# Starting state-space scans from the constant 1, with the carried state folded into the first decay

## The diff under test

All scans of chunks that carry a state start from the constant 1. The recurrence's first step is a0 * h0 + b0, so the product a0 * h0 stands in the decays' first column instead of a0. Once for each half chunk, ScalarE makes the a0 of 16 units from the first (or, backward, last) column of dt (`edge_decay`, two Exp of 128 x 16), and GpSimd multiplies them by `state` (`carry`, one product of 128 x 32). For each of the 64 decay tiles of a chunk ScalarE copies one column of that result into the tile, and its Exp then makes the other 511 columns. The opening chunks stay as they were.

```diff
--- before.py
+++ after.py
@@ -64,6 +64,8 @@
 A_UNITS = tuple(A_FIRST + A_STEP * i for i in range(NA))
 B_UNITS = tuple(k for k in range(NU) if k not in A_UNITS)
 NBU, NDG, DIAG = len(B_UNITS), 2, T + 1
+AT_A0 = (60, 20)
+EDGE_S = (31, 13)
 D_UNITS = tuple(k for k in range(NU) if k not in P_UNITS)
 ND, NP = len(D_UNITS), len(P_UNITS)
 ACT_LAG, DVE_LAG = 3, 2
@@ -120,6 +122,11 @@
 
         return isinstance(self.c, int) and self.c == 0
 
+    def carried(self):
+
+        n = self.number()
+        return n - min(n, BATCH) - min(max(n - NCH, 0), BATCH)
+
     def at(self, per_chunk, off):
 
         return self.c * (BATCH * per_chunk) + (per_chunk * (NCH * self.ps + self.d) + off)
@@ -199,7 +206,7 @@
     "w1_in", "w2_in", "yf_in", "yb_in", "jn_in", "jx_in", "join", "ln2",
     "w_in", "w_out", "init", "go", "x_in", "ln", "fill0", "fill1", "drain0", "drain1", "halo", "xi", "z",
     "sp_exp", "sp_ln", "dt_done", "u_ready", "b_st", "b_in0", "b_in1", "c_in0", "c_in1", "da", "dbx", "scan", "save",
-    "c_fill", "d_zero", "d_init", "d_st", "d_in0", "d_in1", "a_fill", "weigh_d", "weigh_p", "turned", "skip", "y_turned", "y_evac",
+    "c_fill", "a0", "edge", "d_zero", "d_init", "d_st", "d_in0", "d_in1", "a_fill", "weigh_d", "weigh_p", "turned", "skip", "y_turned", "y_evac",
     "y_out", "xn_in", "xn_out",
 ]
 
@@ -395,6 +402,7 @@
         odd_sum = sb("odd_sum", [1, 1])
         dbB = sb("dbB", [P, T])
         Ct = sb("Ct", [P, BATCH, TS, 2 * DS])
+        edge = sb("edge", [P, NU, 2])
         Bs = sb("Bs", [P, 2, BP, T])
         Cs = sb("Cs", [P, 2, T])
         dBx = sb("dBx", [P, NDBX, 2, T])
@@ -409,6 +417,13 @@
 
         def flip(ch):
             return slice(None, None, -1) if rev(ch) else slice(None)
+
+        def edge_col(ch):
+            return T - 1 if rev(ch) else 0
+
+        def carries(ch, k):
+
+            return has(ch, k) and not ch.go(k).opens()
 
         def has(ch, k):
 
@@ -1150,6 +1165,16 @@
                     ins = act.activation(xn[:, s, :], xy[:, s, :], ACT.Identity, scale=mv[:, s, 3:4], bias=mv[:, s, 5:6])
                 ins.then_inc(S["ln"], 1)
 
+            def edge_decay(ch, half):
+
+                q, t = ch.batch, edge_col(ch)
+                act.wait_ge(S["dt_done"], ch.at(2, half + 1))
+                for m in (2 * half, 2 * half + 1):
+                    col = COL_A + m * DS
+                    ins = act.activation(edge[:, half * DS:(half + 1) * DS, m - 2 * half], cols[:, ch.ps, col:col + DS],
+                                         ACT.Exp, scale=dt[q][:, m, t:t + 1])
+                ins.then_inc(S["a0"], 1)
+
             def decay(ch, k):
 
                 j, m = divmod(k, 2)
@@ -1158,7 +1183,10 @@
                     if ch.first() and half == 0:
                         act.wait_ge(S["a_cols"], 3)
                         act.sem_inc(S["go"], 1)
-                    act.wait_ge(S["dt_done"], ch.at(2, half + 1))
+                    if ch.opens():
+                        act.wait_ge(S["dt_done"], ch.at(2, half + 1))
+                    else:
+                        act.wait_ge(S["edge"], 2 * ch.carried() + half + 1)
                 if j in A_UNITS:
 
                     if m == 0:
@@ -1167,10 +1195,14 @@
                 else:
                     wait(act, S["scan"], ch.at(STEPS, k - NDA + 1))
                     out = DA[ch.at(STEPS, k) % NDA][:, :]
-                m += 2 * half
-                col = COL_A + m * DS + s
-                act.activation(out, dt[ch.batch][:, m, :], ACT.Exp, scale=cols[:, ch.ps, col:col + 1]
-                               ).then_inc(S["da"], 1)
+                col = COL_A + (m + 2 * half) * DS + s
+                src = dt[ch.batch][:, m + 2 * half, :]
+                if not ch.opens():
+                    t = edge_col(ch)
+                    act.copy(out[:, t:t + 1], edge[:, j, m:m + 1])
+                    inner = slice(0, T - 1) if rev(ch) else slice(1, T)
+                    out, src = out[:, inner], src[:, inner]
+                act.activation(out, src, ACT.Exp, scale=cols[:, ch.ps, col:col + 1]).then_inc(S["da"], 1)
 
             def keep_uT(ch, k):
                 for m in range(2):
@@ -1211,6 +1243,10 @@
             def body(ch):
                 for k in range(STEPS):
                     decay(ch, k)
+                    if k == AT_A0[1] and carries(ch, 0):
+                        edge_decay(ch, 1)
+                    if k == AT_A0[0] and carries(ch, 1):
+                        edge_decay(ch.go(1), 0)
                     if ch.number() == NCH - 2 and 0 <= k - DIAG_AT < KI * DCONV:
                         second_diag(k - DIAG_AT)
                     if ch.first() and k % 2 == 0 and k // 2 < len(copies):
@@ -1295,6 +1331,13 @@
                 pool.wait_ge(S["sp_ln"], ch.at(2, half + 1))
                 pool.tensor_tensor(dt[q][:, m, :], dt[q][:, m, :], u[q][:, m, :], ALU.add).then_inc(S["dt_done"], 1)
 
+            def carry(ch, half):
+
+                units = slice(half * DS, (half + 1) * DS)
+                pool.wait_ge(S["a0"], 2 * ch.carried() + half + 1)
+                pool.tensor_tensor(edge[:, units, :], edge[:, units, :], state[:, ch.batch, units, :], ALU.mult
+                                   ).then_inc(S["edge"], 1)
+
             def make_u(ch, half):
                 q = ch.batch
                 m = slice(2 * half, 2 * half + 2)
@@ -1347,6 +1390,10 @@
                         norm(ch.go(2))
                     if k == U_S[0] and has(ch, 1):
                         make_u(ch.go(1), 0)
+                    if k == EDGE_S[1] and carries(ch, 0):
+                        carry(ch, 1)
+                    if k == EDGE_S[0] and carries(ch, 1):
+                        carry(ch.go(1), 0)
 
             def prologue(ch):
                 pool.memset(ident[:, :], 0.0).then_inc(S["const"], 1)
@@ -1415,7 +1462,7 @@
                     dve.wait_ge(S["p_sum"], 2 * NPIECE)
                     dve.sem_inc(S["go"], 1)
                 dve.wait_ge(S["da"], ch.at(STEPS, i + 1))
-                initial = 0.0 if ch.opens() else state[:, q, k, m:m + 1]
+                initial = 0.0 if ch.opens() else 1.0
                 o, da = h[:, k % NH, m, flip(ch)], DA[ch.at(STEPS, i) % NDA][:, flip(ch)]
                 if k in A_UNITS:
                     dve.wait_ge(S["a_fill"], ch.at(2 * NA, 2 * A_UNITS.index(k) + m + 1))
```

## The computation

```python
dA = jnp.exp(dt[..., None] * A)                       # decays
dBx = (dt * xi)[..., None] * Bm[:, :, None, :]        # what enters
def step(h, inp):
    a, bx, c = inp
    h = a * h + bx
    return (h, jnp.einsum('bds,bs->bd', h, c))
h0 = jnp.zeros((Bb, D_INNER, D_STATE), x.dtype)
_, ys = jax.lax.scan(step, h0, (dA, dBx, Cm))         # over L = 4096
```

## Baseline

| | before |
|---|---|
| median of 3 runs | 4694.71 us (4694.35 to 4695.56) |
| the profiled execution, its own time | 4689.58 us |
| its span | 4687.8 us |
| busy PE / PEld | 95% / 72% |
| busy DVE / ACT / POOL | 83% / 66% / 71% |
| 1792 scans with a state operand | 2180.3 us |
| 256 scans from a constant 0 | in chunks 0, 1, 16 and 17 (216 from a bank, 40 from SBUF) |

### One profiled run, no edit

How to read it: one execution, slowest core, us unless ns; L and a number is a source line. 1 busy time by engine, 2 the same in 40 slices (tenths; PEclk the granted TensorE clock), 3 DMA queues, 4 the chain that set the end, 5 groups by cost and what they waited for, 6 DMA issues and landing times. The chain is left out here.

```text
span 4687.8 us, 67113 instructions
## 1 busy us (share of the span) xinstructions
PE 4460.8 (95%) x24932; PEld 3380.9 (72%) x24932; DVE 3888.0 (83%) x4136; ACT 3108.7 (66%) x5163; POOL 3311.2 (71%) x1543
## 2 busy tenths in 40 slices
PE   8999999999999999999999999999899999999999
PEld 3676666666666666767666676766688888888888
DVE  6999999999999999999999999999854545444442
ACT  6777777777777777777777777777444444444443
POOL 5999999999999999999999999999710000000000
PEclk9999999999999999999999999999899999999999
DMA  8545544445554544454444445445410101010100
GB/s 300 171 136 152 141 143 138 140 137 141 146 146 139 153 132 136 138 142 144 140 134 133 140 130 149 139 134 157 159 68 29 40 23 37 32 37 32 37 23 10
DMA packets 297737, 545.77 MB, mean 116 GB/s; under 512 B 101889, under 2 KB 186625, under 8 KB 262785
## 3 DMA queue, kind: packets, MB, share of 16 engines
q1 hardware_dynamic: 296512, 529.91, 38.4%
q10 hardware_dynamic: 896, 11.54, 0.7%
HBM read 502.77 MB, written 50.14 MB: 118 GB/s over the span
## 5 line engine op out<-in xcount | busy, mean ns | idle before, releaser
L1425 DVE TENSOR_TENSOR_SCAN m_h<-bank,m_state,m_dBx 128x512 f32<-128x512 f32 x1512 | 1838.2, 1268 | 28.1 <-ACT bank L1172 27.3
L889 PEld LDWEIGHTS bank<-ident,m_h 128*128 128x128 f32 x8192 | 972.0, 143 | 529.3 <-issue 370.5
L889 PE MATMUL bank<-ident,m_h 128*128 128x128 f32 x8192 | 1209.0, 277 | 74.2 <-DVE m_h L1433 61.8
L1320 POOL TENSOR_TENSOR m_dBx<-u,m_Bs 128x1024 f32<-128x1024 f32 x432 | 1017.3, 2378 | 1.5 <-DMA m_Bs<-b_dram 0.8
L1320 POOL TENSOR_TENSOR m_dBx<-m_u,m_Bs 128x1024 f32<-128x1024 f32 x432 | 1016.8, 2377 | 0.0
L1331 POOL TENSOR_TENSOR m_h<-m_h,m_Cs 128x1024 f32<-128x1024 f32 x384 | 909.6, 2369 | 55.9 <-ACT m_state L1104 55.2
L1433 DVE TENSOR_TENSOR m_h<-m_h,bank 128x1024 f32<-128x1024 f32 x640 | 769.5, 1202 | 16.4 <-PE bank L871 14.0
L1172 ACT ACTIVATE bank<-m_dt,cols 128x512 f32<-128x512 f32 x864 | 585.9, 689 | 210.5 <-DVE m_h L1425 207.6
L1172 ACT ACTIVATE bank<-dt,cols 128x512 f32<-128x512 f32 x864 | 585.3, 688 | 187.9 <-DVE m_h L1425 184.8
L304 POOL TENSOR_TENSOR mvj<-mvj,norm_c 128x4 f32<-128x4 f32 x16 | 16.5, 1034 | 971.7 <-DVE mvj L265 971.7
L871 PEld LDWEIGHTS bank<-ident,m_Ct 128*128 128x128 f32 x2560 | 303.2, 138 | 344.8 <-issue 189.6
(11 more groups left out here) (186 smaller groups left out, 5824.1 us busy)
## 6 DMA issues: line engine op xcount, KB each, us to landing
m_Bs<-b_dram SPq DMA_DIRECT2D x256, 1024.0 KB, 5.6
m_Cs<-c_dram SPq DMA_DIRECT2D x384, 256.0 KB, 3.6
m_dg<-d_dram SPq DMA_DIRECT2D x160, 256.0 KB, 3.9
xx<-in_x SPq DMA_DIRECT2D x16, 512.0 KB, 5.8
xn_dram<-xx SPq DMA_DIRECT2D x16, 512.0 KB, 3.2
yb_dram<-m_ysb SPq DMA_DIRECT2D x16, 512.0 KB, 3.3
xx<-xn_dram SPq DMA_DIRECT2D x16, 512.0 KB, 3.8
x_dram<-m_ysb SPq DMA_DIRECT2D x16, 512.0 KB, 3.3
```

The source lines that it names most:

```text
L889: mm = pe.matmul(YB[b][:, o:o + P], h[:, k % NH, m, tok:tok + P], ident[:, :], start=(s == 0 and o == 0), stop=False, is_transpose=True, s ...
L1320: pool.tensor_tensor(dBx[:, dbx_ring(ch, k) % NDBX, :, :], u[ch.batch][:, m, :], Bs[:, k // BP % 2, k % BP, :].unsqueeze(1).broadcast_to(( ...
L1425: dve.tensor_tensor_scan(o, decays, share, initial, ALU.mult, ALU.add).then_inc(S["scan"], 1)
```

## Timing with the edit

Run time stayed within half a per cent, down by 0.18%.

| | before | after |
|---|---|---|
| median (20 runs each, side by side) | 4692.27 us (4689.23 to 4696.37) | 4683.9 us (4682.08 to 4685.65) |
| ratio after / before, 95% interval | | 0.9982 (0.9976 to 0.9988) |
| span of the profiled execution | 4687.8 us | 4681.6 us |
| VectorE (DVE) busy | 3888.0 us | 3800.5 us |
| ScalarE (ACT) busy | 3108.7 us | 3279.4 us |

8.4 us faster. VectorE is busy 87.5 us less, ten times that gain, and ScalarE 170.7 us more.

The account below looks back on a forecast made before the run. The prediction took GpSimd and VectorE to share the limit, with GpSimd the bound once scans are quicker. 17 us gained minus 15 for products gave 2, plus a few for VectorE's slack: 4690 us, between 4650 and 4730.

Parts of the forecast that it names:

- band of no change: Whole kernel time within 0.2% of the time before, given a chance of 0.35.
- Step 1: In the 28 carried chunks GpSimd and VectorE share the limit, busy 198.01 and 198.83 us of 202 (two chunks).
- Step 2: VectorE's scans without the state operand in the 28 carried chunks gain about 0.6 us a chunk, 17 us in all.
- Step 3: Two small products a carried chunk on GpSimd, 0.27 us each, cost 0.5 us a chunk, or 15 us.
- Step 4: 64 one-column copies a carried chunk add 6 to 12 us to ScalarE's 77, which still fits in 101.
- The prediction's own way to a slower kernel: Copies delay ScalarE's decays, GpSimd waits another 1 us a chunk: about 4718 us; chance of over 0.2% slower 0.32.

## Afterwards

### Why the prediction was right on the time and wrong on its parts

The prediction was 4690 us, practically no change, with 2 us and a little more gained; measured were 4683.9 us, 8.4 us (0.18%) faster, inside its range and inside its band of no change. But three of the four terms of its sum were wrong, and their errors cancelled.

**The main cause.** VectorE sets the pace of the scan part of the kernel before, in which it is busy 98.6% of the time. The constant start took 87.5 us off its busy time, and 77 us of this came back as waits of VectorE: before the scans it sat idle 110.7 us instead of 40.3, before its weighing by C 22.8 instead of 16.4. -87.5 + 70.4 + 6.4 = -10.7 us, against 8.4 us measured. The gain went to two places. The constant start alone makes the kernel 29.1 us faster, and not 90, because ScalarE and TensorE, with unchanged work, could not always deliver at the quicker pace (VectorE's waits for them tell so). The change's own column copies and small Exps on ScalarE, ahead of every carried decay, then cost 20.5 us; the product on GpSimd costs nothing measurable. Most of the waits stand in one place: twice a chunk ScalarE turns from the decays to two other activations between two table loads for some 4.6 us, and VectorE, with three tiles of lead at most, runs out of decays. VectorE's waits right behind these are 35.4 us before, 59.0 with the constant start alone and 77.7 in the change. No run moved this work of ScalarE, so what it would give back isn't measured.

The same ledger on VectorE, read from each profile, comes within 3 us of the differences of the medians. "Idle" is VectorE's idle time before all scans and before all weighings by C; a chunk is the median length of the carried chunks of each pass. "ScalarE's part alone" makes and copies the first columns, but keeps the state operand in the scans and has no product; "GpSimd relieved" leaves out half of its product dt * x, "ScalarE relieved" all but 16 of 512 columns of its scaling of x by D. The ledger shows where the time lies and proves no cause; against the spans of the same profiled executions it is up to 4.5 us off (the change: -10.7 against -6.2).

| kernel | busy | idle: scans | idle: weighing | sum, against before | measured | chunk, backward / forward |
|---|---|---|---|---|---|---|
| before | 3888.0 | 40.3 | 16.4 | | | 103.2 / 102.1 |
| constant start alone | 3798.4 | 82.5 | 33.0 | -30.8 | -29.1 | 102.3 / 101.2 |
| ScalarE's part alone | 3891.4 | 71.5 | 9.1 | +27.3 | +26.5 | 104.3 / 102.7 |
| its four Exps without the copies | 3888.5 | 43.8 | 15.9 | +3.5 | +4.4 | 103.3 / 102.1 |
| the change without GpSimd's product | 3800.2 | 112.4 | 22.7 | -9.4 | -8.5 | 103.3 / 101.7 |
| the change | 3800.5 | 110.7 | 22.8 | -10.7 | -8.4 | 103.3 / 101.7 |
| before, GpSimd relieved | 3887.7 | 41.4 | 16.2 | +0.6 | -2.3 | 103.2 / 102.1 |
| the change, GpSimd relieved | 3799.3 | 111.1 | 24.8 | -9.5 | -8.0 | 103.3 / 101.7 |
| the change, ScalarE relieved | 3801.8 | 105.6 | 22.8 | -14.5 | -12.1 | 102.8 / 101.7 |

**Step 1, "GpSimd shares the limit": wrong.** It rested on busy shares of 98% on both engines. With half of GpSimd's product dt * x left out, 69 us in all, the kernel before took 4689.03 us against 4691.28, within the uncertainty (0.9984 to 1.0003), and the changed kernel stayed at 0.9982; chunks kept their length in both. GpSimd's only notable wait, for the copies of the last columns, grew from 49.7 to 112.4 us in the kernel before: it had been held by VectorE all along. In the changed kernel GpSimd is even the busier of the two (98.7% of the carried chunks' time against 95.8%) and still doesn't set the pace. The Trainium skill, in "Perfetto Trace Analysis", section "Identifying Performance Opportunities", says to take the engine with the highest occupancy as the one to optimize first, and then to look at what blocks it in its gaps. In the trace of the kernel before this agrees: the first half names VectorE, though by 198.83 us against 198.01 of 202 only, and the second bears it out, as GpSimd's gaps ended with work that VectorE releases and VectorE's gaps were few and short.

**Step 2, "the quicker scans are worth 17 us": too small.** With the constant start alone, 29.1 us came through; on top of ScalarE's part it was 35 us (4717.94 to 4682.85), and this part of the sum should have been 29. The 17 us came from GpSimd's idle time in the opening chunks, whose scans already started from a constant. As GpSimd is not the bound, its idle time measured nothing. VectorE's full saving would have been wrong too: with the constant start alone, of 89.6 us of busy time two thirds turned into waits, for ScalarE from 38.2 to 77.0 us and for TensorE's spread of C from 14.0 to 28.5 us. The trace of the kernel before had the price, in the length of its chunks. The forward pass's opening chunks (16 and 17, scans from a constant) last 101.2 us each and the carried ones behind them 102.1. This is 0.9 us a chunk, or 25 us over 28 chunks, and with the constant start alone the carried chunks became 0.9 us shorter in both passes. In that kernel GpSimd is busy 99% of the carried chunks' time, and no run relieved it there. But the opening chunks, with scans from a constant too, kept their 101.2 us when it was relieved in the kernel before. TensorE, busy for 94 to 95% of a carried chunk, was relieved in no run.

**Step 3, "GpSimd's products cost 15 us": wrong by its premise.** Their length was right (267 ns, estimated 0.27 us), but they lie off the path: without them the kernel was 8.5 us faster than before, with them 8.4, and the chunks have the same length.

**Step 4, "ScalarE's copies fit in its idle time": wrong, and the largest miss.** The 0.09 us that a copy holds up the next activation was right. ScalarE was busy only 154.47 of 202 us and I took the rest as room. Its part alone made the kernel 26.5 us slower, of which the four small Exps a chunk are about 4 and the copies about 22; with the quick scans in place it cost 20.5 us (4662.31 to 4682.85). ScalarE runs at most three decay tiles ahead, and between them it evacuates banks and makes other activations, so its idle time lies where it waits for a bank to come free and not where VectorE waits for it. VectorE waits where ScalarE has just spent 4.6 us on other activations and table loads. About an eighth of its added busy time (20.5 of 175.7 us) reached the measured time. How much of that is the copies' load and how much their place in front of each decay stays open: with 47 us of other work (the scaling of x by D) taken off ScalarE in the changed kernel the backward chunks became 0.5 us shorter and the forward ones not at all, and the gain in time, 3.7 us, is within the uncertainty of the two ratios. The prediction's own way to a slower kernel had the decays come late, as they did, but let GpSimd pay for it; GpSimd's waits for the state copies fell, from 49.7 to 35.6 us between 280 and 3300 us, and VectorE paid.

The sum in measured terms: -29.1 (scans) + 20.5 (ScalarE's part) + 0.1 (products) = -8.5 us, against -8.4 measured. The prediction's -17 + 15 + 0 came near it by chance.

### What to carry to other kernels

Where a part of the kernel already runs in the way that a change proposes, compare its length with that of the rest and not its engines' idle times: 101.2 against 102.1 us a chunk gave the worth of the quick scans. When two engines are both 98% busy, ask what ends the short waits of each: the one whose waits end with the other's work is a follower, and shortening it changes nothing. Idle share is no measure of room on an engine that feeds the bound through a short ring; look for the places where it turns to other work for longer than the ring lasts, and count what it adds ahead of each tile. Here an eighth of it came back as waits of the bound engine. And a saving on the bound engine should be discounted for the suppliers that must keep up: here a third of it came through with nothing added.

### What the runs showed of the hardware

The state operand of a scan costs VectorE about 0.06 us. Timeline of the kernel before (start, duration; x2 is two scans back to back), then of the kernel after:

```profile
1951.05 2.45 DVE L1425 TENSOR_TENSOR_SCAN m_h<-bank,m_state,m_dBx 128x512 f32<-128x512 f32 x2
1953.42 0.67 DVE L1402 TENSOR_TENSOR m_z<-bank,m_z 128x512 f32<-128x512 f32 x1
```

```profile
1951.68 2.33 DVE L1472 TENSOR_TENSOR_SCAN m_h<-bank,m_dBx 128x512 f32<-128x512 f32 x2
1953.92 0.66 DVE L1449 TENSOR_TENSOR m_z<-bank,m_z 128x512 f32<-128x512 f32 x1
```

From the start of a pair to the next instruction's it is 2.37 us with the operand and 2.24 without, 0.065 us a scan. Over all scans that the next instruction follows without idle time it is a little less: 1181 ns from start to start with the operand (mean of 1744, kernel before) and 1123 without (1826, after), 58 ns. Over 1792 scans this would be 104 us, but VectorE's busy time fell by 87.5, or 49 ns a scan. Instructions back to back overlap by some 0.08 us (a pair lasts 2.45 us and the next starts at 2.37), and where VectorE waits this overlap is lost; that this makes up the whole difference is not shown.

A small copy on ScalarE lasts 0.19 us but holds up the next instruction by 0.09. The Trainium skill, "Perfetto Trace Analysis", section "Optimizing Scalar/DVE Operations", gives about 93 ns of overhead a ScalarE instruction on SBUF and says that the profiled latency is about twice that; this case's trace agrees, with 0.09 and 0.19 us for a copy of 128x4 from SBUF to SBUF. Where the copy writes one column of a PSUM bank it holds up the next by 0.09 us too, and its median duration is 0.16.

A load of an activation table on ScalarE takes 1.28 us, each of the 193 times in the kernels before and after.
